# Where VectorE takes the gate's product in steps 1 to 23 of a fused attention and feed-forward kernel

## The diff under test

VectorE's `gate(s)` moves from behind the attention work of the step's first place to ahead of it, right behind the remainder of the step before, in steps 1 to 23. In step 0 and in steps 24 to 71 it stays. Nothing is added or removed, and no other engine's program changes.

```diff
                     add_quarter(BACK_AT[s])
                 if s and s - 1 not in ROUTED:
                     split_h(s - 1)
+                if 0 < s < MOE0:
+                    gate(s)
                 if s in START:
                     tick1(START[s], 0)
                 for k, n in beside(s, 0):
                     tick(k, n + 1)
                 if s in BACK_AT and s != MOE0 + 1:
                     add_quarter(BACK_AT[s])
-                gate(s)
+                if s == 0 or s >= MOE0:
+                    gate(s)
                 if s - 2 in ROUTED:
                     route_low(ROUTED.index(s - 2))
                 if s >= MOE0:
```

## The computation

```python
x = x + tanh(g_xattn[0]) * L0_xattn(layernorm(x), ctx, ctx)    # 32 heads, 8 kv heads, softmax over 64 keys
x = x + tanh(g_ffn[0])   * L0_ffn(layernorm(x), ...)           # 256 -> 704 -> 256
x = x + tanh(g_xattn[1]) * L1_xattn(layernorm(x), ctx, ctx)    # 16 heads, 4 groups, then @ Wc.T + bc
x = x + tanh(g_ffn[1])   * L1_ffn(layernorm(x), ...)           # 32 experts, top 8

# L0_ffn, weights dequantised as (wq - 128) * scale
h = silu(x @ W_gate.T) * (x @ W_up.T)
y = h @ W_down.T
```

## The kernel as it stood

| what | value |
|---|---|
| time, median of 3 runs | 403.44 us (403.17 to 403.55) |
| the profiled execution's own time | 403.13 us |
| its span in the trace | 401.0 us |
| TensorE matmul busy | 374.6 us, 93% |
| VectorE busy | 297.8 us, 74% |
| ScalarE busy | 230.4 us, 57% |
| GpSimd busy | 184.3 us, 46% |
| 55 to 80 us: TensorE, VectorE, ScalarE busy of 25.00 | 23.71, 19.52, 16.02 us |
| 80 to 115 us: the same of 35.00 | 33.87, 28.88, 22.99 us |
| 115 to 140 us: the same of 25.00 | 21.46, 20.80, 14.55 us |
| granted TensorE clock | 1.00 in each of the three stretches |

### Profiler output for the unedited kernel

The page is one execution under the profiler, slowest core; times in us unless marked ns, Lnnn a source line. Parts: engine busy times, 40 slices in busy tenths (PEclk is TensorE's granted clock), DMA queues, the critical chain, the costliest instruction groups (busy, mean ns, idle before and its releaser), DMA issues.

```text
span 401.0 us, 6954 instructions
## 1 busy us (share of the span) xinstructions
PE 374.6 (93%) x2252; PEld 326.1 (81%) x2252; DVE 297.8 (74%) x600; ACT 230.4 (57%) x463; POOL 184.3 (46%) x209
## 2 busy tenths in 40 slices
PE   6799899999989898989999999999999999999996
PEld 5588789999879887868788878888878888888885
DVE  6689688798878867787677767676876766666674
ACT  4789876567656453665656464544555455554531
POOL 5978454413654112567453254554434435353520
PEclk9999999999999999999999999999999999999999
DMA  5911101110001000233231313233233354333201
GB/s 129 269 34 53 51 13 50 52 47 0 2 4 25 16 13 2 78 101 104 94 105 52 108 43 103 67 112 110 78 99 134 106 164 131 112 119 124 87 1 52
DMA packets 22732, 30.51 MB, mean 76 GB/s; under 512 B 10985, under 2 KB 13801, under 8 KB 22697
## 3 DMA queue, kind: packets, MB, share of 16 engines
q1 hardware_dynamic: 22424, 29.81, 24.9%
q10 hardware_dynamic: 272, 0.26, 0.2%
HBM read 27.57 MB, written 1.18 MB: 72 GB/s over the span
## 4 chain that ended last, share of the span: by engine, by line
PE 52%; DVE 4%; issue 1%; ACT 1%; DVEq 0%; ACTq 0%
PE bank L1417 15%; PE bank L1419 15%; PE bank L1418 15%; PE bank L1314 1%; PE bank L1295 1%; PE bank L1337 1%; PE bank L1275 1%; DVE h_t L1120 1%; DVE t_t L1103 1%; PE bank L1507 1%; DVE t_t L1093 1%; DVE hl L1125 1%; DVE mx L993 0%; ACT wts L728 0%; ACT qt L728 0%
## 5 line engine op out<-in xcount | busy, mean ns | idle before, releaser
L618 POOL TENSOR_TENSOR wl<-wraw,wh 128x768 fp32r<-128x768 f32 x48 | 88.9, 1851 | 92.6 <-DVE hl L1125 92.6
L1417 PE MATMUL bank<-xh,wh 128*128 128x512 f32 (+1 forms) x280 | 105.5, 377 | 2.8 <-DVE t_t L1093 2.5
L1419 PE MATMUL bank<-xh,wl 128*128 128x512 f32 (+1 forms) x280 | 99.8, 356 | 0.0
L1418 PE MATMUL bank<-xl,wh 128*128 128x512 f32 (+1 forms) x280 | 99.7, 356 | 0.0
L728 ACT ACTIVATE hh<-h_t 128x512 fp32r<-128x512 f32 (+1 forms) x72 | 40.2, 559 | 79.0 <-DVE h_t L1120 69.1
L1125 DVE TENSOR_TENSOR hl<-h_t,hh 128x512 fp32r<-128x512 f32 (+1 forms) x72 | 46.8, 650 | 24.1 <-ACT hh L728 23.8
L1417 PEld LDWEIGHTS bank<-xh,wh 128*128 128x128 f32 x280 | 52.8, 188 | 10.9 <-issue 3.2
L1093 DVE SCALAR_TENSOR_TENSOR t_t<-s_t,bank 128x512 f32<-128x512 f32 (+1 forms) x72 | 42.9, 595 | 23.4 <-ACT s_t L872 23.1
L1419 PEld LDWEIGHTS bank<-xh,wl 128*128 128x128 f32 x280 | 52.7, 188 | 7.8
L1418 PEld LDWEIGHTS bank<-xl,wh 128*128 128x128 f32 x280 | 52.9, 189 | 6.8
L1417 PE MATMUL bank<-hh,wh 128*128 128x512 f32 (+1 forms) x140 | 50.1, 358 | 1.4 <-DVE hl L1125 1.4
(11 more groups left out here) (122 smaller groups left out, 577.1 us busy)
## 6 DMA issues: line engine op xcount, KB each, us to landing
wraw<-w SPq DMA_DIRECT2D x54, 384.0 KB, 3.1
msk<-wt_out SPq DMA_DIRECT2D x14, 256.0 KB
kbd<-khl SPq DMA_DIRECT2D x80, 8.0 KB
kbd<-khl SPq DMA_DIRECT2D x40, 16.0 KB
x<-x_in SPq DMA_DIRECT2D x2, 256.0 KB, 3.6
ctx_v<-ctx_in SPq DMA_DIRECT2D x2, 256.0 KB, 6.5
x<-x_in SPq DMA_DIRECT2D x1, 512.0 KB, 5.9
out<-x SPq DMA_DIRECT2D x4, 128.0 KB, 3.2
```

Source lines behind the costliest of these rows:

```text
L618: ops.tensor_tensor(wl[:, slot, :], src, wh[:, slot, :].bitcast(F32), ALU.subtract).then_inc(F.w_split, 1)
L1417: nc.tensor.matmul(o, wh[:, slot, w_sl], rh, start=first, stop=False, skip_group_check=reopened)
L1418: nc.tensor.matmul(o, wh[:, slot, w_sl], rl, start=False, stop=False, skip_group_check=reopened)
L1419: return nc.tensor.matmul(o, wl[:, slot, w_sl], rh, start=False, stop=stop, skip_group_check=reopened)
```

## A guess before measuring

TensorE was taken to bound steps 1 to 17. The terms 2.4 + 1.3 + 0.8 + 0.7 - 1.0 gave +4.2 us, so 407.6 us, between 404.3 and 410.5.

## Timing with the edit

Slower: a run takes 2.4% more time than it did.

The changed kernel takes 413.27 us (412.97 to 413.40, four runs) beside 403.31 us of the kernel before on the same chip: 10.0 us more, a ratio of 1.0242 with a 95% interval of 1.0230 to 1.0255. The profiled execution took 413.35 us with a span of 411.2 us, 10.2 us longer than the span before.

What follows compares the result with a forecast made beforehand.

Steps and rivals of the forecast that it cites:

- the gain, put at 1 us: TensorE's gate products wait 2.3 us in all for VectorE's gate product; about 1 us of that was counted back.
- The loss in step 17: In step 17 the maximum starts behind the late tanh, 2.47 us later, fully on TensorE's path: +2.4 us.
- The loss in step 5 and the one behind it: In step 5 the maximum starts 2 us late, part of it slack ahead of the transposes: +1.3 us with the step behind.
- Step 11: In packed step 11 the attention work stands behind a late tanh by the same pattern as step 5: +0.8 us.
- Scores that wait for a shift in steps 14 to 16: Attention work moves by about the product's 0.41 us, which shows where scores wait for a shift: together +0.7 us.

## Afterwards

### Why the prediction missed in size though the direction held

Forecast was a slower kernel, 407.6 us and at most 410.5; it takes 413.27. The step that failed most took a wait of TensorE to cost its own length and no more: the half clock behind two of the waits cost a further 3.4 us and stood in no term. The second is the gain, put at 1 us, which became a loss of 0.5. The main cause of the loss itself was foreseen, and it is the packed steps 5, 11 and 17. In these TensorE makes the gate product together with the up product, behind its attention work, so the tanh comes late; VectorE, told to take the gate's product first, idles for the tanh and does its attention work after it, and TensorE then waits for that. The new order in the packed steps alone costs 6.3 us (409.57 us), in all other steps alone 1.6 us (404.89 us), and with the packed product moved ahead on TensorE, VectorE's new order kept, 5.5 of the 10.0 us are gone (407.38 us beside 402.90 us of the kernel before in that run), the low clock's share among them. That is shown. The steps of the prediction, one by one:

- **The loss in step 17, put at 2.4 us for the wait: right.** The scores' wait for the shift went from 1.07 to 3.44 us, +2.37, and by the path foreseen: the maximum stood behind the late tanh.
- **The loss in step 5 and the one behind it, put at 1.3 us: about right.** TensorE fell back by 1.63 us from the first place of step 5 to the second place of step 6, and by 1.28 us with the new order in the packed steps alone.
- **Step 11, put at 0.8 us: right.** With the new order in the packed steps alone TensorE lost 0.76 us from the first place of step 11 to step 14, most of it behind the first place of step 12, where step 11's late results reach it.
- **Scores that wait for a shift in steps 14 to 16, put at 0.7 us: half of it, in step 14 alone.** There the wait grew by 0.34 us (1.62 to 1.96). From step 15's first place to step 17's nothing was lost (5.76 us late at the start, 5.75 at the end).
- **The gain of about 1 us from gate products that wait less: failed.** The waits themselves fell by 1.7 us (2.5 to 0.8 us), more than was counted, but nothing of it was kept: from ahead of step 1 to the first place of step 5, before any packed product, TensorE lost 0.5 us. A wait of 0.76 us for the gate's product went there, and in its place TensorE waits 0.69 us for the remainder of the normalised input and 0.32 us for a tile of exponentials, which VectorE now serves later. In total VectorE waits 15.7 us more for the tanh.
- **The clock, not in the sum at all: the largest miss.** The prediction priced a wait of TensorE at its own length, without a reason. In the changed kernel the granted clock fell to 0.5 behind the wait of step 14 and behind that of step 17, and the same matmuls took longer: eight small ones 1.81 us and not 1.01. With TensorE kept at work through these two waits by transposes that nobody reads, the clock stayed at 1.00, and TensorE was 3.36 us earlier when it came to the second half of the second attention; the kernel took 411.11 us, as a slow issue of the keys then took part of that back.

The delay of TensorE, in the order of the program, from the start of the same transposes in the traces of the kernel before and of the changed one: 0.36 us before the change acts, 0.52 in steps 1 to 4, 1.63 to step 6, 0.70 to step 12, 1.16 to step 14, 1.39 to step 15 with the clock at half, 2.37 for the wait of step 17 and 1.21 at half clock behind it, 1.03 to step 18, the first part of it at half clock too: 10.4 us late, against 10.0 us in the times. With TensorE kept at work in the two waits, steps 17 and 18 cost 2.37 us together and the 1.39 are gone.

So without the clock the delay that arises from step 1 on is 6.5 us (from 0.50 to 6.99 us late with TensorE kept at work), 2.3 more than the 4.2 forecast. Of these 1.5 are the gain that did not come and 0.5 arise between steps 6 and 11, for which the forecast had nothing; the packed steps and step 14 came out near their terms.

The low clock also explains best why the parts don't add up, 6.3 and 1.6 us against 10.0: in the profiled executions it falls twice in the changed kernel, once with the packed steps alone, and not at all with the other steps alone. With the packed steps alone, steps 17 and 18 cost 3.86 us, of which 2.37 are the wait; so the clock costs an estimated 1.5 us there and 3.4 in the changed kernel, 1.9 of the 2.1 us of difference. That the difference is the clock and nothing else was not tried by itself.

By the Trainium skill, TensorE: Matmul & The Clock Gate, section Terms, the clock gate passes half or all of the pulses, and the penalty is the throttled time times the share that is held back. The granted 0.50 of these stretches agrees. An estimate by that rule from the two stretches, 6.00 us at a mean of 0.72 and 7.00 us at 0.51, is 1.7 + 3.4 = 5.1 us; measured are 3.36, which decides. That the rest is hidden where a slowed TensorE would have waited anyway is likely and not shown.

### What to carry to other kernels

Before an operation moves ahead in an engine's order, look in every variant of the step at when its input comes: an operation that is ready in most steps may be the last to be ready in a few, and an in-order engine then holds all work behind it. Releasing a consumer earlier gained nothing here, as its next input is made by the same engine and came later. When a change lengthens waits of TensorE, look at the granted clock behind each of them and price the matmuls there at the lower rate; keeping TensorE at work through the wait shows what the clock costs.

### What the runs showed of the hardware

- TensorE's granted clock fell to half behind waits of a few microseconds in the middle of the program: behind 3.44 us and, in the changed kernel, behind 1.96 us. With the packed steps put back the same wait of 1.96 us left it at 1.00, and one of 1.62 us before did so too. The low clock lasted almost 7 us in the changed kernel behind step 17 and about 3.4 us with step 17 alone changed, behind waits of 3.44 and 3.43 us. Executions of one kernel differ too: with the packed steps put back, three took 404.74 to 404.89 us at a mean granted clock of 0.998 or 0.999 and two 406.07 and 406.24 us at 0.994 and 0.995. What tells these cases apart is open.
- With transposes of the identity in the wait the clock stayed at 1.00 in both places.
- Issues of the keys' transfers take 0.69 us by the median, and in each of the eight profiled kernels, the one before among them, two to four of the 120 took over 1 us (up to 1.74 us before the change). Of the last eight issues, at 215 to 230 us, none took over 0.66 us in six kernels; in the two kernels with the added transposes one of them took 1.85 and 1.26 us. Why one is slow just there is open.
